# Rotary halves crossed by ScalarE in place of swap transfers, a two-part exchange of probabilities, and a new order of all engines

**Trace summary.** The page is one execution under the profiler, slowest core; times in us unless marked ns, Lnnn a source line. Parts: engine busy times, 40 slices in busy tenths (PEclk is TensorE's granted clock), DMA queues, the critical chain, the costliest instruction groups (busy, mean ns, idle before and its releaser), DMA issues.

```text
span 1184.8 us, 17045 instructions
## 1 busy us (share of the span) xinstructions
PE 1081.6 (91%) x5636; PEld 869.5 (73%) x5636; DVE 756.2 (64%) x1725; ACT 711.2 (60%) x1248; POOL 634.1 (54%) x516
## 2 busy tenths in 40 slices
PE   9999979989889998998899989898898997999997
PEld 8998867767667766776676767666676676878897
DVE  7544467666666766666676667665666663655786
ACT  5556856555555655565555656555556553687766
POOL 2226755555545554555455545554455453785766
PEclk9999989999999999999999999998999998999999
DMA  4001367676667766776676667666776774221102
GB/s 166 1 7 52 121 122 163 141 163 136 137 144 163 150 145 142 165 152 143 144 169 143 148 139 168 141 141 135 161 147 138 155 149 99 48 68 62 36 1 72
DMA packets 65527, 144.42 MB, mean 122 GB/s; under 512 B 9376, under 2 KB 13600, under 8 KB 65440
## 3 DMA queue, kind: packets, MB, share of 16 engines
q1 hardware_dynamic: 65296, 143.30, 54.1%
q10 hardware_dynamic: 144, 0.03, 0.0%
HBM read 17.47 MB, written 4.19 MB: 18 GB/s over the span
## 4 chain that ended last, share of the span: by engine, by line
PE 45%; DMA 19%; SPq 12%; issue 11%; POOL 8%; ACT 4%; DVE 0%; POOLq 0%; ACTq 0%; DVEq 0%
DMA we<-pT 18%; PE ps_m L493 13%; PE ps_t L680 12%; PE ps_s L493 12%; SPq L2583 9%; POOL work L2314 2%; POOL work L2318 2%; PE ps_m L656 2%; PE ps_m L672 2%; POOL qk_lo L2325 2%; PE ps_t L643 2%; ACT work L1217 1%; SPq L2575 1%; SPq L2574 1%; PE ps_m L680 1%
## 5 line engine op out<-in xcount | busy, mean ns | idle before, releaser
L2314 POOL TENSOR_TENSOR work<-work,rope 128x512 f32<-128x512 f32 x128 | 164.7, 1287 | 373.8 <-DMA work<-work 352.1
L1266 ACT ACTIVATE prob_b<-ps_s,nmax 128x640 f32<-128x640 f32 (+3 forms) x136 | 219.5, 1614 | 221.4 <-DVE nmax L1842 221.1
L1842 DVE CUSTOM_DVE_ANT_0 ps_s<-ps_s,causal 128x128 f32<-128x128 f32 (+7 forms) x272 | 206.5, 760 | 171.4 <-PE ps_s L493 167.8
L680 PE MATMUL ps_t<-we,values 128*128 128x512 f32 (+3 forms) x432 | 186.1, 578 | 80.3 <-DMA we<-pT 80.3
L680 PEld LDWEIGHTS ps_t<-we,values 128*128 128x128 f32 x432 | 84.8, 202 | 159.9 <-issue 149.2
L2325 POOL TENSOR_TENSOR qk_lo<-work,qk_hi 128x512 fp32r<-128x512 f32 x128 | 164.6, 1300 | 36.9 <-ACT qk_hi L1223 36.7
L2318 POOL TENSOR_TENSOR work<-work 128x512 f32<-128x512 f32 x128 | 165.2, 1290 | 10.0
L493 PE MATMUL ps_s<-qk_hi 128*128 128x384 f32 (+5 forms) x384 | 153.6, 400 | 6.0 <-POOL qk_lo L2325 5.4
L1857 DVE STREAM_TRANSPOSE pT<-prob_b 128x640 f32<-128x640 f32 (+1 forms) x112 | 116.6, 1041 | 54.1 <-DMA we<-pT 37.0
L493 PE MATMUL ps_s<-qk_lo,qk_hi 128*128 128x384 f32 (+5 forms) x384 | 135.0, 351 | 0.0
L493 PE MATMUL ps_s<-qk_hi,qk_lo 128*128 128x384 f32 (+5 forms) x384 | 133.8, 348 | 0.0
(11 more groups left out here) (244 smaller groups left out, 2620.6 us busy)
## 6 DMA issues: line engine op xcount, KB each, us to landing
we<-pT SPq DMA_DIRECT2D x112, 512.0 KB, 8.8
work<-work SPq DMA_DIRECT2D x256, 128.0 KB, 2.4
early_pT<-shared_ln SPq DMA_DIRECT2D x112, 256.0 KB, 5.5
wst<-in_head_qk SPq DMA_DIRECT2D x16, 256.0 KB, 3.4
acc<-in_x_tiles SPq DMA_DIRECT2D x8, 256.0 KB, 8.0
wo_st<-in_L_ffn_wo SPq DMA_DIRECT2D x16, 128.0 KB, 3.8
wst<-in_pair_v SPq DMA_DIRECT2D x8, 256.0 KB, 4.5
x_rows<-acc SPq DMA_DIRECT2D x4, 512.0 KB, 3.6
```

What stands on the lines that cost most here:

```text
L680: return pe.matmul(out, values[:, s, j, h * HD:(h + 1) * HD], probs_, start=j == 0, stop=last)
L1266: act.activation(to, scores_, ACT.Exp, bias=nmax[:, u % 2, i:i + 1], scale=-1.0, accum_out=rsum[:, u % 2, i:i + 1]).then_inc(exp_done.sem, ...
L1842: dve.tensor_tensor_reduce(s, s, causal[:, T - (i + 1) * P:T], -1.0, ABOVE_ALL, ALU.add, ALU.min, accum_out=nmax[:, u % 2, i:i + 1]).then_ ...
L2314: pool.tensor_tensor(qs[:, x % 2, :], qs[:, x % 2, :], sin_t[:, c * CH:(c + 1) * CH], ALU.mult).then_inc(sin_done.sem, sin_done.up(u, x))
```

**Timings so far.**

| | before |
|---|---|
| time, median of 3 runs | 1187.75 us (1182.06 to 1193.07) |
| the profiled execution: time, span | 1186.58 us, 1184.8 us |
| TensorE (PE) busy | 1081.6 us, 91% |
| VectorE (DVE) busy | 756.2 us, 64% |
| ScalarE (ACT) busy | 711.2 us, 60% |
| GpSimd (POOL) busy | 634.1 us, 54% |
| DMA queue 1 | 143.30 MB, 54.1% of 16 engines |
| mean granted clock of TensorE | 0.963 |

**Task.**

```python
def _rotate_half(x):
    x1, x2 = jnp.split(x, 2, axis=-1)
    return jnp.concatenate((-x2, x1), axis=-1)
...
q = (h @ wq + bq).reshape(b, s, H, HD).transpose(0, 2, 1, 3)   # k, v alike
q = q * cos + _rotate_half(q) * sin                            # k alike
scores = jnp.einsum('bhqd,bhkd->bhqk', q, k) / math.sqrt(HD)
scores = jnp.where(causal[None, None], scores, jnp.finfo(jnp.float32).min)
probs = jax.nn.softmax(scores.astype(jnp.float32), axis=-1).astype(q.dtype)
out = jnp.einsum('bhqk,bhkd->bhqd', probs, v)
out = out.transpose(0, 2, 1, 3).reshape(b, s, H * HD)
return out @ wo + bo
```

**Change tried.** ScalarE reads the projection's PSUM bank twice, 64 partitions at a time, adds the bias and writes each half into the other half's place of `qs`, which has four buffers instead of two; `qb` and the swap transfers are gone. The exchange of the second half is issued as two parts, key tiles 0 to 3 and key tiles 4 to 7, each with a semaphore of its own. The lists of TensorE, ScalarE, VectorE and SyncE in `head(u)` have a new order.

```diff
@@ ScalarE
-                before = q_before(u, x, 2)
+                before = q_before(u, x, 4)
                 if before:
-                    act.wait_ge(swap_of(*before).sem, swap_of(*before).at(*before))
-                act.activation(qb[:, x % 2, :], m_bank("q", u, x), ACT.Identity,
-                               bias=bqk[:, j, head_:head_ + 1]).then_inc(qb_done.sem, qb_done.up(u, x))
+                    act.wait_ge(rope_done.sem, rope_done.at(*before))
+                half, bank = HD // 2, m_bank("q", u, x)
+                act.activation(qs[0:half, x, :], bank[half:HD], ACT.Identity, bias=bqk[half:HD, j, head_:head_ + 1])
+                act.activation(qs[half:HD, x, :], bank[0:half], ACT.Identity,
+                               bias=bqk[0:half, j, head_:head_ + 1]).then_inc(crossed.sem, crossed.up(u, x))
...
                 add_bias(n, 0)
+                add_bias(n, 1)
                 exponent(u, 4)
-                add_bias(n, 1)
+                high_qk(n, 0)
                 exponent(u, 5)
-                exponent(u, 6)
-                add_bias(n, 2)
-                exponent(u, 7)
-                high_qk(n, 0)
+                high_qk(n, 1)
                 if by_blocks(u - 1):
                     high_o(u - 1, 1)
-                high_qk(n, 1)
+                exponent(u, 6)
+                copy_values(v_next, 2 * half_of(u))
+                exponent(u, 7)
+                add_bias(n, 2)
+                exponent(n, 0)
                 add_bias(n, 3)
...
@@ TensorE
             def near_outputs(u):
                 pe.wait_ge(v_copied.sem, v_copied.at(values_of(u), 3))
+                pe.wait_ge(exchanged[2].sem, exchanged[2].at(u))
...
                 project_q(n, 0)
+                project_q(n, 1)
                 scores(u, 4)
-                scores(u, 5)
-                project_q(n, 1)
                 if by_blocks(u - 1):
                     far_outputs(u - 1, 0)
-                scores(u, 6)
-                project_q(n, 2)
-                scores(u, 7)
+                scores(u, 5)
                 if by_blocks(u - 1):
                     far_outputs(u - 1, 1)
+                scores(u, 6)
+                if by_blocks(u - 1):
                     near_outputs(u - 1)
+                scores(u, 7)
+                project_v(v_next, 2 * half_of(u))
+                out_project(u - 1, 1, 0)
+                scores(n, 0)
+                project_q(n, 2)
+                scores(n, 1)
+                out_project(u - 1, 1, 1)
                 project_q(n, 3)
                 early_outputs(u)
-                out_project(u - 1, 1, 0)
-                scores(n, 0)
-                out_project(u - 1, 1, 1)
-                scores(n, 1)
-                project_v(v_next, 2 * half_of(u))
+                project_v(v_next, 2 * half_of(u) + 1)
                 scores(n, 2)
+                scores(n, 3)
                 out_project(u, 0, 0)
-                scores(n, 3)
-                project_v(v_next, 2 * half_of(u) + 1)
                 out_project(u, 0, 1)
@@ VectorE
+                rotate(n, 0)
                 row_max(u, 4)
-                rotate(n, 0)
+                rotate(n, 1)
                 invert(u, 0)
                 row_max(u, 5)
...
-                rotate(n, 1)
                 turn_probs(u, 4)
                 row_max(u, 6)
                 turn_probs(u, 5)
-                row_max(u, 7)
-                rotate(n, 2)
-                turn_probs(u, 6)
-                turn_probs(u, 7)
                 if by_blocks(u - 1):
                     low_o(u - 1, 1)
+                row_max(u, 7)
+                turn_probs(u, 6)
+                row_max(n, 0)
+                accumulate(u - 1, 1, 0)
+                turn_probs(u, 7)
...
@@ SyncE
-            def exchange(u, c):
-                sp.wait_ge(turn_done.sem, turn_done.at(u, TC * c + TC - 1))
-                sp.wait_ge(pv_mm.sem, pv_mm.at(u - 1, c))
-                source, to = (x.rearrange("p (g n) -> p g n", g=4) for x in (turned[c], moved[c]))
+            def exchange(u, part):
+                c = 0 if part == 0 else 1
+                if part < 2:
+                    sp.wait_ge(turn_done.sem, turn_done.at(u, TC * c + TC - 1))
+                    sp.wait_ge(pv_mm.sem, pv_mm.at(u - 1, c))
+                source, to = (x.rearrange("p (g j n) -> p g j n", g=4, n=P) for x in (turned[c], moved[c]))
+                tiles = tiles_of(1) if part == 2 else tiles_of(0)
                 for g in range(4):
-                    sp.dma_start(to[:, g, :], source[g * Q4:(g + 1) * Q4, :, :]).then_inc(exchanged[c].sem, 16)
-                exchanged[c].up(u)
+                    sp.dma_start(to[:, g, tiles, :], source[g * Q4:(g + 1) * Q4, :, tiles, :]).then_inc(
+                        exchanged[part].sem, 16)
+                exchanged[part].up(u)
...
                 exchange(u, 1)
+                exchange(u, 2)
                 if by_blocks(n):
                     exchange(n, 0)
```

More of the change, by code:

```diff
@@ L172, in build @@
         work = sb("work", [P, 7, CH])
-        qb, qs, qc = work[:, 0:2, :], work[:, 2:4, :], work[:, 4:7, :]
+        qs, qc = work[:, 0:4, :], work[:, 4:7, :]
         gelu = work[:, 0:2, :]
@@ L293, in build @@
         first_lo = event("first_lo", all4[:8])
-        qb_done = event("qb_done", heads4)
-        swapped = [event(f"swapped_{s}", [(u, x) for u, x in heads4 if x % 2 == s], 32) for s in range(2)]
+        crossed = event("crossed", heads4)
         sin_done = event("sin_done", heads4)
@@ L309, in build @@
         turn_done = event("turn_done", [(u, i) for u in TURNED for i in range(NT)])
-        exchanged = [event(f"exchanged_{c}", [(u,) for u in TURNED], 4 * 16) for c in range(NC)]
+        exchanged = [event(f"exchanged_{part}", [(u,) for u in TURNED], 4 * 16) for part in range(3)]
         first_mm = event("first_mm", first4)
@@ L437, in m_bank @@
             return ps_m[:, n, :] if n < 2 else ps_t[:, n - 2, :]
-        def swap_of(u, x):
-            return swapped[x % 2]
         def ring3(u, x):
@@ L1451, in head @@
                 add_bias(n, 0)
+                add_bias(n, 1)
                 exponent(u, 4)
-                add_bias(n, 1)
+                high_qk(n, 0)
                 exponent(u, 5)
-                exponent(u, 6)
-                add_bias(n, 2)
-                exponent(u, 7)
-                high_qk(n, 0)
+                high_qk(n, 1)
                 if by_blocks(u - 1):
                     high_o(u - 1, 1)
-                high_qk(n, 1)
+                exponent(u, 6)
[3 more added lines that the diff above has]
+                exponent(n, 0)
                 add_bias(n, 3)
-                high_o(u, 0)
-                exponent(n, 0)
                 if r == 0:
@@ L1468, in head @@
                     high_o_weights(p + 1, 0)
+                high_o(u, 0)
+                exponent(n, 1)
                 high_qk(n, 2)
-                copy_values(v_next, 2 * half_of(u))
-                exponent(n, 1)
+                copy_values(v_next, 2 * half_of(u) + 1)
                 exponent(n, 2)
@@ L1474, in head @@
                 exponent(n, 3)
-                copy_values(v_next, 2 * half_of(u) + 1)
             def ends():
@@ L1804, in rotate @@
                     dve.wait_ge(rope_ld, 32)
-                dve.wait_ge(qb_done.sem, qb_done.at(u, x))
+                dve.wait_ge(crossed.sem, crossed.at(u, x))
                 before = q_before(u, x, 3)
@@ L1853, in turn_probs @@
                 elif i % TC == 0:
-                    dve.wait_ge(exchanged[c].sem, exchanged[c].at(u - 1))
+                    for part in ((0,), (1, 2))[c]:
+                        dve.wait_ge(exchanged[part].sem, exchanged[part].at(u - 1))
                 to = turned[c].rearrange("p (g j i q) -> p j i g q", g=4, i=TC, q=Q4)[:, 0:i + 1, i % TC, :, :]
@@ L2083, in head @@
                 turn_probs(u, 5)
-                row_max(u, 7)
-                rotate(n, 2)
-                turn_probs(u, 6)
-                turn_probs(u, 7)
                 if by_blocks(u - 1):
                     low_o(u - 1, 1)
+                row_max(u, 7)
[3 more added lines that the diff above has]
+                turn_probs(u, 7)
+                rotate(n, 2)
+                accumulate(u - 1, 1, 1)
+                row_max(n, 1)
                 rotate(n, 3)
[L2091 to L2094, removed]
                 low_o(u, 0)
@@ L2097, in head @@
                     turn_probs(n, 0)
-                accumulate(u - 1, 1, 1)
                 row_max(n, 2)
+                row_max(n, 3)
                 if r == 0:
@@ L2105, in head @@
                     turn_probs(n, 1)
-                row_max(n, 3)
+                accumulate(u, 0, 0)
                 if by_blocks(n):
                     turn_probs(n, 2)
-                accumulate(u, 0, 0)
+                accumulate(u, 0, 1)
                 if by_blocks(n):
                     turn_probs(n, 3)
-                accumulate(u, 0, 1)
```

(23 more changed lines are left out.)

**Estimate beforehand.** The prediction took TensorE's wait for the second half's exchange as the bound: 80.3 us stall plus 45 us clock, floor 1063 us. At 25.7 us a head it took 3.6 x 28 = 100 us off 1187.75: 1088 us, between 1064 and 1128.

**After the run.** The edit saved 10.6% of the run time.

The changed kernel takes 1061.0 us, the median of 4 runs (1060.02 to 1063.11), beside 1186.06 us for the kernel before (4 runs): the ratio is 0.8942, 95% interval 0.8896 to 0.8989. That is faster by 125 us, more than the 100 us that were forecast, and 3 us under the low end of the range.

A forecast was written before the change was run, and what follows sets the result against it.

The forecast's parts named there:

- That one wait bounds the heads, and costs twice: TensorE mid-kernel: waiting for the second half's exchange costs 80.3 us in 27 stalls, plus 45 us of lowered clock.
- a floor at 1063 us: Whole kernel: 1187.75 us less 125 us of stall and lost clock, near 1063 us.
- The length of a head before: Heads' loop before the change, from one tile-4 transpose to the next: 29.3 us on average.
- the forecast's own three terms: One head's loop: 12.3 us to tile 7's transpose end, 2.5 us until exchange issue, 15.2 us to landing.
- TensorE's own work: TensorE per head, without the exchange's stalls and lost clock: about 24.7 us.
- The head after: Heads' loop after the change: 25.7 us, as fixed orders seldom mesh fully; 3.6 x 28 = 100 us less.
- the wait of the exchange behind the last swap: SyncE's queue in each head: the exchange is issued 2.5 us late behind the last swap; the change removes this.
- landing takes about 15 us: Second half's exchange in each head: 15.2 us from issue to landing.
- the stretch from tile 4's transpose to the end of tile 7's: Each head's loop: new order and split exchange shorten this part from 12.3 us to 9 to 10.5 us.
- ScalarE has room for two passes: ScalarE in the heads: two passes for one per projection, four a head, fit, with 521 us busy of 900.
- The way to a slower end: Exchange: eight smaller transfers land 5 us later, loop near 30 us, kernel 1200 us; slower by over 1%: chance 0.04.

**Why the prediction was wrong in size, and mostly right in the way the time went.**

The main cause: the kernel before was held by a closed loop of 30.01 us a head (the mean of 27), from a head's transposed probabilities through the exchange, the DMA that moves them to where TensorE multiplies them with the values, to the next head's, while TensorE had only about 25.4 us of work in it. The change made the loop shorter than that work, and TensorE now runs through the heads almost without a wait: in their middle it is busy for 250.00 of 250 us at a clock of 1.00. The crossing by ScalarE is the largest piece of it: alone it brought the kernel from 1188.27 to 1078.88 us and the loop to 25.81 us; 3.0 of these 4.2 us are the exchange's wait in SyncE's list behind the transfers that swapped the rotary halves. With the two-part exchange added, and the old lists kept, it took 1062.74 us, the same as the whole change with 1061.0 us.

- That one wait bounds the heads, and costs twice: right. It was priced at 80.3 us of stall and 45 us of clock, 125 us together, with a floor at 1063 us; the change gave 125 us. Both halves show in the pages: TensorE's idle time fell by 83.6 us, from 103.2 to 19.6, and its busy time by 41.6 us, from 1081.6 to 1040.0. That the sum came out to the microsecond is in part luck, as one term was 3 us too small and the other 3 us too large. The forecast did not trust its own floor: its range began at 1064 us, and of the 3 us that it missed by, 1.7 are the lower median of the kernel before (1186.06 us, not 1187.75). The Trainium skill, TensorE: Matmul & The Clock Gate, section "HAM oscillation — how this bites in real kernels", describes the same pair, a wait for a DMA in every round of a loop and matmuls at half the clock behind it. The trace agrees: 0.50 granted behind a stall before, and 1.00 throughout the heads after.
- The length of a head before was taken as 29.3 us: this is the step that failed most. It was the mean of two neighbouring loops (30.0 and 28.6 us); over all 28 units it is 30.01 us, which is also what the forecast's own three terms, 12.3, 2.5 and 15.2 us, add up to. The 0.7 us missing are 20 us over 28 heads. The same error put TensorE's own work at 24.7 us; with 30.01 us it is 30.01 - 80.3/27 - 45/28 = 25.4 us, and 25.45 us was measured.
- The head after was forecast as 25.7 us, an allowance of 1.0 us above TensorE's work because fixed lists seldom mesh fully. It came out at 25.45 us: here they do mesh. This is 0.25 x 28 = 7 us. Both terms together are 27 us, the distance from 1088 to 1061. That this fits so closely is partly chance: there are 27 such loops and not 28, and by them 123 us of the 125 us come from the loop.
- That the wait of the exchange behind the last swap goes: right, and it was put at 2.5 us from one head, where the mean was 3.01 us. That landing takes about 15 us also without the swaps' traffic: right, with the crossing alone the exchange was there 14.53 us after its first issue, against 14.92.
- That the new order, with the split, shortens the stretch from tile 4's transpose to the end of tile 7's to 9 to 10.5 us: wrong in the mechanism, though the number came out, at 10.42 us as the mean of 28 units. With the old lists the same stretch was 9.10 us with the crossing alone, and 8.76 us with the crossing and the split, so the new lists made it longer. They bring nothing that can be measured: without them the ratio is 0.8941, with them 0.8942. What they do is put the output products that need the first part of the exchange ahead of the scores of tile 5, and the rest of the products ahead of those of tile 7. With the exchange in one piece, that stretches the way from the first of these products to the end of tile 7's transpose from 11.10 to 16.97 us, and the kernel took 1241.39 us, slower than before. It is the split that makes the new lists harmless.
- That ScalarE has room for two passes: right. Its busy time rose from 711.2 to 809.6 us, 76% of the span, and it holds TensorE up for 2.1 us in all.
- The way to a slower end, later landing of the smaller transfers, did not happen, and the opposite did: the eight of them land in 4.8 us each at the median, where four of twice the size took 8.8 us, and all of the exchange is there 12.86 us after its first issue instead of 14.92.

The pieces do not add up: the crossing alone brought 109 us, the split alone 84 us (1187.43 to 1103.25 us), both together 125 us. Each shortens the same loop, and what lies below TensorE's own work is worth nothing.

Three things stay open. A run in which ScalarE issued the same swaps took 1375.82 us, since the rotary chain then waited for them, so the place in SyncE's list was not tested with all else equal. The split gave the exchange both a second semaphore and smaller transfers that are all there 2 us sooner; no run separates the two. And whether the new lists would pay in a kernel whose TensorE had less to do was not tried.

**What to carry to other kernels.**

Where one engine waits for the same thing in every round, add up the closed loop that feeds it (queueing, transfer, and the steps back to the start) over all rounds, not over two, and compare it with the engine's own work: an edit that brings the loop below that work, and opens no other wait, gets the whole wait and the lost clock back, and further ones get nothing. A transfer that is short by itself can be dear by what stands behind it in the same list. A new order of steps should be tried with and without the pieces that it comes with, as it may depend on them.

**What the runs showed that was not expected.**

- Small transfers of the rotary halves, 1 MB a head, cost little by their bytes: the exchange arrived 0.4 us earlier without them (14.53 us after its first issue instead of 14.92). They cost 3.0 us a head by standing ahead of it: in the timeline of the kernel before, the exchange is issued 0.09 us behind the last swap, which itself waits for the head's fourth projection and its bias pass.
- Eight transfers of 256 KB brought the 2 MB of the exchange sooner than four of 512 KB: after 12.86 us instead of 14.92, and after 12.80 us also where the swap transfers stayed. Why is not shown.
- The price of a wait is set by the whole loop: with the new lists and the exchange in one piece 2 us more a head were expected, and the loop became 31.94 us, with a mean stall of 112.9/27 = 4.2 us. It did not build up from head to head: it was 4.4 us in the first of these loops already.
- Keeping the swap transfers under the new lists took the kernel to 1349.63 us, with TensorE waiting 210.0 us for the exponentials that the late rotary chain held back, where it had waited 0.6 us for them: the list that suits a kernel without these transfers is the wrong one for a kernel with them.
